# Row products of ctx from four buffers, expert weights loaded later, another order of the last pair's products

## What was changed

The row products of tiles 5 to 15 move into slots 8 to 11 and use four buffers, which lie where the left side of P1 lay until slot 7; tiles 0 to 4 keep the single buffer, one to a slot. SyncE's loads of the expert output weights (`load_bt`), before in slots 11 to 13, go behind the first ctx tiles of the pairs. ScalarE's list for pair 0 splits the expert input ahead of the ctx tile and weights. For the last pair, the first transposition of z goes ahead of P3 of the pair before, the products run in the order P1, P2, P7, P6, P5, P4, P3, and P1, P2 and P4 wait for fewer splits (`o_count` gives the place of a product in the order). The scores wait for the row products of their own pair, no longer for all.

```diff
+        cfree = [at(f"cfree{i}", 64 + 4 * i, [P, D]) for i in range(4)]
+        C_OF_SLOT = {1: (0,), 2: (1,), 3: (2,), 4: (3,), 6: (4,), 8: range(5, 9), 9: range(9, 13), 10: (13, 14),
+                     11: (15,)}
+        def c_rows(t):
+            return cbuf if t < 5 else cfree[(t - 5) % 4]
+        def o_count(p, m):
+            return 7 * p + 1 + ({P2: 1, P7: 2}.get(m, m) if p == NPAIR - 1 else m)
...
             def load_c(t):
-                if t > 0:
-                    sp.wait_ge(c_done, t)
-                sp.dma_start(cbuf[:], ctx[t * P:(t + 1) * P, :]).then_inc(c_in, 16)
+                sp.dma_start(c_rows(t)[:], ctx[t * P:(t + 1) * P, :]).then_inc(c_in[t % 4], 16)
...
-            C_SLOTS, c_tiles = (1, 2, 4, 6, 8, 9, 10), iter(range(1, NT))
             for s in range(NS):
-                for n in range(3 if s in (9, 10) else 2):
-                    t = next(c_tiles, None) if s in C_SLOTS else None
-                    if t is not None:
+                for t in C_OF_SLOT.get(s, ()):
+                    if 0 < t < 5:
+                        sp.wait_ge(c_done, t)
+                        load_c(t)
+                if s == 8:
+                    sp.wait_ge(sl_done, Q4 * 8)
+                    for t in range(5, 9):
+                        load_c(t)
+                if s in (9, 10):
+                    for t in range(4 * s - 27, min(4 * s - 23, NT)):
+                        sp.wait_ge(c_done, t - 3)
                         load_c(t)
...
                 if s == 11:
-                    sp.wait_ge(sl_done, Q4 * 11)
-                    load_bt(P1)
-                    load_bt(P7)
                     sp.wait_ge(c11_st, 32)
                     load_xs(0, 0)
                     load_xs(0, 1)
-                    sp.wait_ge(c_done, NT)
+                    sp.wait_ge(c_done, 5)
                     load_cn(0, 1)
                 if s == 12:
                     sp.wait_ge(ring_lo, 4 * (7 + P4) + 4)
                     load_cn(0, 0)
-                    sp.wait_ge(sl_done, Q4 * 12)
-                    load_bt(P2)
-                    load_bt(P6)
...
                     load_cn(1, 1)
-                    sp.wait_ge(sl_done, Q4 * 13)
-                    load_bt(P5)
-                    load_bt(P4)
+                    for m in (P1, P7, P2, P6):
+                        sp.wait_ge(sl_done, Q4 * 12)
+                        load_bt(m)
             sp.wait_ge(att_done, 1)
             load_cn(1, 0)
             sp.wait_ge(c12_set, 4 * NPR)
             store_c(NPR - 1, 1, a4).then_inc(c12_st, 16)
             sp.wait_ge(sl_done, Q4 * NS)
-            load_bt(P3)
+            for m in (P5, P4, P3):
+                load_bt(m)
...
                     if q >= 1:
-                        act.wait_ge(o_done, 7 * q)
+                        act.wait_ge(o_done, o_count(q - 1, P2))
...
                     act.wait_ge(zr_set, 2 * q + 2)
+                    if q >= 1:
+                        act.wait_ge(o_done, 7 * q)
                     copy(zs[:, ZA22, 0], zr[:, 1, 2:4], zc_hi)
...
-                if p + 2 < NPAIR:
+                if 1 <= p < NPAIR - 2:
                     split_cn(p + 2, 0)
-                if p == 0:
-                    split_bt(P5)
                 if p + 1 < NPAIR:
                     split_xnt(p + 1, 0)
                     normalize(p + 1, 1)
+                if p == 0:
+                    split_cn(p + 2, 0)
+                    split_bt(P5)
...
+                if 1 <= p < NPAIR - 2:
+                    split_cn(p + 2, 1)
+                if p + 1 < NPAIR:
+                    split_xnt(p + 1, 1)
                 if p == 0:
                     split_bt(P4)
                     split_bt(P3)
-                if p + 2 < NPAIR:
                     split_cn(p + 2, 1)
-                if p + 1 < NPAIR:
-                    split_xnt(p + 1, 1)
...
-                if s in C_SLOTS:
-                    c_column(next(c_tiles))
+                for t in C_OF_SLOT.get(s, ())[0:2]:
+                    c_column(t)
...
-                if s in C_SLOTS:
-                    c_column(next(c_tiles))
+                for t in C_OF_SLOT.get(s, ())[2:3]:
+                    c_column(t)
...
-                if s in (9, 10):
-                    c_column(next(c_tiles))
+                for t in C_OF_SLOT.get(s, ())[3:4]:
+                    c_column(t)
...
-            take_o12(NPAIR - 2)
             q = NPAIR - 1
             dve.wait_ge(zr_set, 2 * q + 1)
-            dve.wait_ge(o_done, 7 * q)
+            dve.wait_ge(o_done, o_count(q - 1, P2))
             dve.wait_ge(zc_hi, 4 * q + 1)
...
+            take_o12(q - 1)
+            dve.wait_ge(o_done, 7 * q)
             dve.wait_ge(zr_set, 2 * q + 2)
...
                 if p == 0:
                     pe.wait_ge(ident_in, 16)
-                    pe.wait_ge(c_done, NT)
                     pe.wait_ge(u2_set, Q4 * NPR)
...
+                pe.wait_ge(c_done, 2 * p + 2)
                 xt = xt0 if p == 0 else xt1
...
-                pe.wait_ge(zc_lo, 4 * p + {P1: 1, P7: 3, P2: 3, P6: 4, P5: 4, P4: 4, P3: 4}[m])
+                pe.wait_ge(zc_lo, 4 * p + {P1: 1, P7: 3, P2: 1, P6: 4, P5: 4, P4: 2, P3: 4}[m])
...
+                if p == NPAIR - 1:
+                    transpose_z(p, 0)
...
+            q = NPAIR - 1
+            pe.wait_ge(o12_set, q)
+            out_product(q, P1)
+            pe.wait_ge(o21_set, q)
+            out_product(q, P2)
+            pe.wait_ge(zr_set, 2 * q + 2)
+            out_product(q, P7)
+            pe.wait_ge(op1_set, q + 1)
+            out_product(q, P6)
...
```

More of the change, by code:

```diff
@@ L184, in gated_xattn_moe @@
         c11_st, c22_st, c21_st, c12_st = (sem(n) for n in ("c11_st", "c22_st", "c21_st", "c12_st"))
-        c_in, x_in, c_done, x_done, x1s_sum, x1s_mean = (
-            sem(n) for n in ("c_in", "x_in", "c_done", "x_done", "x1s_sum", "x1s_mean"))
+        c_in = sems("c_in", 4)
+        x_in, c_done, x_done, x1s_sum, x1s_mean = (
+            sem(n) for n in ("x_in", "c_done", "x_done", "x1s_sum", "x1s_mean"))
         gb_in, xt_in = sem("gb_in"), sem("xt_in")
@@ L875, in _ @@
                 if p >= 1:
-                    act.wait_ge(o_done, 7 * q + 1)
+                    act.wait_ge(o_done, o_count(q, P1))
                     if q >= 1:
@@ L885, in _ @@
                 if p >= 1:
-                    act.wait_ge(o_done, 7 * q + 2)
+                    act.wait_ge(o_done, o_count(q, P7))
                     if q >= 1:
@@ L898, in _ @@
                     normalize(p + 1, 1)
+                if p == 0:
+                    split_cn(p + 2, 0)
+                    split_bt(P5)
                 if 1 <= p < NPAIR:
-                    act.wait_ge(o_done, 7 * q + P5 + 1)
+                    act.wait_ge(o_done, o_count(q, P5))
                     if q >= 1:
@@ L1085, in c_column @@
             def c_column(t):
-                dve.wait_ge(c_in, 16 * (t + 1))
-                nc.vector.scalar_tensor_tensor(cbuf[:], cbuf[:], 1.0, v_bc[:], ALU.mult, ALU.mult,
+                dve.wait_ge(c_in[t % 4], 16 * (t // 4 + 1))
+                nc.vector.scalar_tensor_tensor(c_rows(t)[:], c_rows(t)[:], 1.0, v_bc[:], ALU.mult, ALU.mult,
                                                accum_out=c_cols[:, t:t + 1]).then_inc(c_done, 1)
@@ L1165, in take_o11 @@
             def take_o11(p):
-                dve.wait_ge(o_done, 7 * p + P2 + 1)
+                dve.wait_ge(o_done, o_count(p, P2))
                 dve.wait_ge(v11_set, p + 1)
@@ L1170, in take_ou2 @@
             def take_ou2(p):
-                dve.wait_ge(o_done, 7 * p + P6 + 1)
+                dve.wait_ge(o_done, o_count(p, P6))
                 dve.wait_ge(op1_set, p + 1)
@@ L1178, in take_o21 @@
             def take_o21(p):
-                dve.wait_ge(o_done, 7 * p + P4 + 1)
+                dve.wait_ge(o_done, o_count(p, P4))
                 dve.wait_ge(v21_set, p + 1)
@@ L1183, in take_o12 @@
             def take_o12(p):
-                dve.wait_ge(o_done, 7 * p + P3 + 1)
+                dve.wait_ge(o_done, o_count(p, P3))
                 dve.wait_ge(v12_set, 2 * p + 2)
                 tt(x_of(p, 0, 1), ps[:, o_banks(P3), :], x_of(p, 0, 1), ALU.add).then_inc(o12_set, 1)
-            C_SLOTS, c_tiles = (1, 2, 4, 6, 8, 9, 10), iter(range(NT))
             for s in range(NS):
@@ L1319, in _ @@
             own.done(tt(x_of(q, 1, 1), x_of(q, 1, 1), o_e[:], ALU.add))
-            dve.wait_ge(o_done, 7 * q + P5 + 1)
+            dve.wait_ge(o_done, o_count(q, P5))
             tt(x_of(q, 1, 1), x_of(q, 1, 1), ps[:, o_banks(P5), :], ALU.add).then_inc(o22_set, 1)
@@ L1512, in _ @@
             transpose_xn(0, 1)
-            for p in range(NPAIR + 1):
+            for p in range(NPAIR):
                 if p < NPAIR:
@@ L1574, in _ @@
                         pe.wait_ge(pt_lo, p + 2)
-                    transpose_z(p, 0)
+                        transpose_z(p, 0)
                     if p >= 1:
@@ L1578, in _ @@
```

(8 more changed lines are left out.)

## The program it belongs to

```python
def _L0_xattn_ref(text, features, Wq, bq, Wk, bk):        # 16 batches of 128 tokens
    Q = jnp.einsum('btx,dx->btd', text, Wq) + bq
    K = jnp.einsum('bpx,dx->bpd', features, Wk) + bk
    scores = jnp.einsum('btd,bpd->btp', Q, K) * scale
    attn = jax.nn.softmax(scores, axis=-1)
    return jnp.einsum('btp,bpd->btd', attn, features)

def _L0_ffn_ref(x, A_w, B_w, Wq_w, keys):                 # 64 experts of rank 8, top 16
    q = jnp.einsum('bsd,rd->bsr', x, Wq_w)
    scores = jnp.einsum('bsr,er->bse', q, keys)
    top_vals, top_idx = jax.lax.top_k(scores, TOP_K)
    top_w = jax.nn.softmax(top_vals, axis=-1)
    gate = jnp.sum(jax.nn.one_hot(top_idx, NUM_EXPERTS) * top_w[..., None], axis=-2)
    z = jnp.einsum('bsd,nd->bsn', x, A_w).reshape(..., NUM_EXPERTS, RANK)
    z_gated = (z * gate[..., None]).reshape(..., BOTTLENECK)
    return jnp.einsum('bsn,on->bso', z_gated, B_w) * SCALING

x = x + jnp.tanh(g_xattn[0]) * _L0_xattn_ref(_layernorm(x), ctx_4096, Wq, bq, Wk, bk)
x = x + jnp.tanh(g_ffn[0]) * _L0_ffn_ref(_layernorm(x), A_w, B_w, Wq_w, keys)
```

## The kernel as it stood

| | |
|---|---|
| median of 3 runs | 582.47 us (581.27 to 584.28) |
| profiled execution, its own time | 580.12 us, span 578.3 us, mean granted TensorE clock 0.96 |
| busy in the span | TensorE 526.3 us (91%), VectorE 357.2 (62%), ScalarE 276.3 (48%), GpSimd 264.0 (46%) |
| matmuls of the 14 slots (line 1386) | 672, 162.3 us busy, 18.4 us idle before them |
| row products of ctx on VectorE (line 1087) | 16, 23.7 us busy, mean 1.48 us, 24.0 us idle before them, all until the ctx load |
| load of a ctx row tile for them (512 KB) | median 3.3 us from issue to landing |
| store of a quarter to scratch (1 MB) | median 6.7 us |

### One profiled run, no edit

The page is one execution under the profiler, slowest core; times in us unless marked ns, Lnnn a source line. Parts: engine busy times, 40 slices in busy tenths (PEclk is TensorE's granted clock), DMA queues, the critical chain, the costliest instruction groups (busy, mean ns, idle before and its releaser), DMA issues.

```text
span 578.3 us, 7780 instructions
## 1 busy us (share of the span) xinstructions
PE 526.3 (91%) x2798; PEld 453.7 (78%) x2798; DVE 357.2 (62%) x756; ACT 276.3 (48%) x511; POOL 264.0 (46%) x209
## 2 busy tenths in 40 slices
PE   8999999999889498749969699999999999999857
PEld 7888888888668376538759599998989899989745
DVE  5977546587585345754664826665666747575256
ACT  6654136596746275102527553545463544544121
POOL 2322555455830000021827393866849392946450
PEclk9999999999989899789989989999999999999888
DMA  4469711157383733678688434180725436111012
GB/s 169 164 214 323 260 41 36 37 182 256 145 318 128 281 109 110 223 244 301 222 296 282 146 93 127 57 307 19 268 97 207 158 129 238 55 73 41 34 48 97
DMA packets 48565, 94.49 MB, mean 163 GB/s; under 512 B 2944, under 2 KB 21504, under 8 KB 48400
## 3 DMA queue, kind: packets, MB, share of 16 engines
q1 hardware_dynamic: 45936, 85.34, 42.4%
q10 hardware_dynamic: 2592, 8.66, 4.4%
HBM read 75.12 MB, written 18.87 MB: 163 GB/s over the span
## 4 chain that ended last, share of the span: by engine, by line
PE 54%; DMA 15%; DVE 12%; ACT 9%; issue 5%; POOL 4%; SPq 0%; DVEq 0%; POOLq 0%; ACTq 0%
PE ps L1354 15%; PE ps L1462 14%; PE ps L1481 10%; DMA xbuf<-in_x 7%; PE ps L1423 5%; PE ps L1386 3%; PE ps L1443 3%; DMA cbuf<-in_ctx 3%; ACT xbuf L699 3%; POOL xs L480 2%; PE ps L1452 2%; DMA g_scratch<-a 2%; ACT xbuf L704 2%; DVE cbuf L1087 1%; DMA cn_raw<-in_ctx 1%
## 5 line engine op out<-in xcount | busy, mean ns | idle before, releaser
L1386 PE MATMUL ps<-ring,lhs 128*128 128x512 f32 x672 | 162.3, 402 | 18.4 <-DVE ring L918 9.2
L1386 PEld LDWEIGHTS ps<-ring,lhs 128*128 128x128 f32 x672 | 129.6, 194 | 49.9 <-DVE ring L918 11.8
L1462 PE MATMUL ps<-art,xnt 128*128 128x288 f32 x768 | 110.4, 301 | 0.8 <-DVE xs L1115 0.8
L1462 PEld LDWEIGHTS ps<-art,xnt 128*128 128x128 f32 x768 | 105.6, 192 | 2.2 <-DVE xs L1115 1.6
L1481 PE MATMUL ps<-bt,zs 128*128 128x512 f32 x336 | 84.6, 401 | 8.2 <-DVE zs L918 5.7
L1354 PE MATMUL ps<-wq,wk 128*128 128x512 f32 x384 | 87.4, 389 | 1.0 <-ACT wq L634 1.0
L1354 PEld LDWEIGHTS ps<-wq,wk 128*128 128x128 f32 x384 | 71.9, 188 | 16.3 <-ACT wk L604 1.2
L1481 PEld LDWEIGHTS ps<-bt,zs 128*128 128x128 f32 x336 | 62.8, 192 | 21.3 <-issue 8.2
L480 POOL TENSOR_TENSOR cn<-cn_raw,cn 128x512 fp32r<-128x512 f32 x32 | 42.3, 1347 | 42.2 <-ACT cn L604 42.2
L480 POOL TENSOR_TENSOR a<-a,a 128x512 f32<-128x512 f32 x8 | 12.3, 1570 | 95.6 <-DVE a L918 95.6
L918 DVE TENSOR_TENSOR ring<-bq,ring 128x512 fp32r<-128x512 f32 x40 | 40.1, 1025 | 24.2 <-ACT ring L604 24.2
(11 more groups left out here) (144 smaller groups left out, 768.6 us busy)
## 6 DMA issues: line engine op xcount, KB each, us to landing
bq<-in_ctx_t SPq DMA_DIRECT2D x8, 1024.0 KB, 7.3
xbuf<-in_x ACTq DMA_DIRECT2D x16, 512.0 KB, 3.2
cbuf<-in_ctx SPq DMA_DIRECT2D x16, 512.0 KB, 3.3
g_scratch<-a SPq DMA_DIRECT2D x8, 1024.0 KB, 6.7
xt<-in_x_t SPq DMA_DIRECT2D x8, 1024.0 KB, 7.2
gb<-g_scratch SPq DMA_DIRECT2D x8, 1024.0 KB, 9.6
xs<-in_x SPq DMA_DIRECT2D x16, 512.0 KB, 4.3
cn_raw<-in_ctx SPq DMA_DIRECT2D x16, 512.0 KB, 8.6
```

The costliest lines, as they stand in the source:

```text
L1386: last = nc.tensor.matmul(ps[:, s % 2 * 4 + b, :], lhs[m][:, a, k, b * P:(b + 1) * P], ring[:, k, c, :], start=(k == 0 and q == 0), stop=( ...
L1462: last = nc.tensor.matmul(ps[:, 2 * i + h, 0:ZC], xnt[i][:, a, k, :], art[:, c, k, h, :], start=(n < 2), stop=(n >= 46))
```

## Expected

It took the kernel to be bound by TensorE, idle for about 52 of 578 us. Terms of 7 + 10 + 4 + 1 = 22 us off 582.5 gave 560.5 us, range 551 to 573.

## Measured

The kernel now needs 2.9% less time.

The changed kernel takes 565.32 us (median, 563.7 to 568.68) beside 582.03 us for the kernel before: ratio 0.9714, 95% interval 0.9662 to 0.9766, so 16.7 us less. The profiled execution after took 565.05 us (span 563.2), 15.1 us less than the one before.

A forecast was written before the change was run, and what follows sets the result against it.

The forecast's parts named there:

- The store of C21 goes out sooner, 7 us.: Slot 8: with fewer ctx loads queued ahead, the store leaves near 179 instead of 187.23 us; 7 us back.
- the third term: First ctx tile of the pairs: less traffic, ScalarE splits expert input earlier; 4 us together with the first transposes.
- Of the 17.6 us of waits for U2 and the ring, 10 come back; VectorE is close to full in slots 8 and 9.: Scores and ring entries: four buffers remove most waits, though slots 8 and 9 hold four products each; 10 of 17.6 us.
- Less traffic for the first ctx tile, and two splits of 0.95 us moved off the path: 4 us.: First pairs: late ctx load meets less traffic, expert input split before ctx tile and weight; 4 us with first transposes.
- The last pair gains only 1 us, because its bank is freed behind GpSimd.: Final pair's first product waits 5.7 us for its split; its bank's releasing addition waits for GpSimd; 1 us back.
- The way it could have gone wrong: Slots 8 and 9: four products each delay VectorE's ring, weights late for first expert outputs; 587 us, slower 0.03.

## Looking back

### Why the direction was right and the gain smaller than forecast

The forecast was 22 us less, 560.5 us; 16.7 us less came, 565.32 us, inside the range. The main cause of the gain is that VectorE, in slots 8 to 10, no longer waits for one ctx load after each row product. With a single buffer it waited 24.0 us in nine such waits, five of them, 14.5 us, in those slots, and as its list is in order, the splits of the ring, C11 and U2 (the sum that the first pair's scores wait for) stood behind them. In the trace with four buffers no wait for such a load is left, and U2 starts 12.5 us sooner. With the loads of tiles 8 to 15 left out of the kernel before, and their products run at their old places on old contents, it took 566.5 us where the kernel before took 582.2 (ratio 0.976, interval 0.972 to 0.981). That run also lost 4 MB of traffic, but the changed kernel, which moves all of it, starts the scores as early (247.1 and 247.6 us, 259.0 before).

Point by point:

- **"The store of C21 goes out sooner, 7 us."** The mechanism is right and the size of the term is wrong: about half a microsecond of the 7 came. The store was issued at 176.3 us, as soon as its data stood, in place of 187.2, and the addition that needs its buffer (it forms slot 8's right side) started 6.4 us sooner. But the forecast took VectorE's wait for this store as the last one in slot 8. ScalarE, which writes the high halves of the ring, works its list in order too, and between two ring entries of slot 8 it waits for an x tile. SyncE had just issued four ctx loads of 512 KB (from 193.81 us), and that x load, issued at 195.94, landed after 8.45 us in place of the median of 3.4. TensorE waited 6.0 us for the ring, and of 6.4 us 1.2 were left when slot 10's right side was formed, 0.7 of them older than any changed line. Without those four loads the x load landed in 3.28 us, the wait went, and the kernel took 559.9 us, 5.4 less: this is the largest part of the shortfall. That 559.9 lies so near the forecast of 560.5 is partly luck, as the third term below gave nothing and gains that no term named stood in for it. The x load comes from ScalarE's queue and the ctx loads from SyncE's. The Trainium skill, page "DMA: Bandwidth & Descriptors", section "Issuing engines are not separate DMA queues", says that transfers issued by either run on the same 16 DMA engines and interleave. The trace agrees: 8.45 us beside the four, 3.28 without them. The earlier store seems to have a price of the same kind, which that run leaves in: it landed at 185.2 us, but VectorE came to slot 8's right side only at 191.4, because a ring split ahead of it waited 8.2 us for ScalarE, and ScalarE for an x tile that was issued 2.1 us after the store and took 6.17 us (the x tile in its place took 3.06 before). No run tried this apart.
- **"Of the 17.6 us of waits for U2 and the ring, 10 come back; VectorE is close to full in slots 8 and 9."** Right in size: between the forming of slot 10's right side and U2 the lead grew from 1.21 to 12.45 us, by 11.2. Counted as waits of TensorE, the 8.4 us for U2 went, and those for the ring, without the new one of 6.0, are 6.4 in place of 9.2. VectorE was close to full only from that right side on: busy 20.6 of the 23.3 us from 211.0 to 234.3, but 1.0 of the 11 before them. Three more products than before stand in slots 8 to 11 (11 for 8), and VectorE's idle time moved: waits of its ring splits for ScalarE rose from 38.5 to 60.9 us, 10.4 of them the wait behind the late x tile.
- **"Less traffic for the first ctx tile, and two splits of 0.95 us moved off the path: 4 us."** Wrong step. That load took 6.31 us after and 6.29 before, so the weights had not slowed it. The splits only changed places: they still come before the scores of the third pair, and both are in the chain as before. From the start of the first pair's scores to that of the third's the lead grew by 1.5 us, but all of it while the first scores ran, in 3.89 us in place of 5.38, at a granted clock of 0.93 in place of 0.69; from their end to the third pair's it grew by nothing. That part belongs to the buffers: in the two profiled runs with four of them no wait for U2 stands before these scores, and they took 3.57 and 3.89 us; in the four with one they followed a wait of 3.0 to 9.5 us and took 5.38 to 6.59. With this part and the last pair's order alone the kernel took 580.6 us beside 582.2, ratio 0.9994 (0.9972 to 1.0015): at most 1.6 us, and possibly nothing.
- **"The last pair gains only 1 us, because its bank is freed behind GpSimd."** The reason was right, the size smaller still: the first product of the last pair waits 5.4 us against 5.7, now for that addition in place of the split, and from there to the end the lead grew 0.4 us.
- **The way it could have gone wrong** (VectorE's four products in a slot hold back the ring): the 6.0 us ring wait comes from the x load, not from the products; the longest ring wait without those loads was 2.5 us, with the products still run. The changed kernel's other ring waits from slot 8 on were 0.6 and 0.3 us and, in slot 10, 2.1 us for a split that stood behind two products. No wait of TensorE for the later weights is in the trace; their splits on ScalarE stand in the chain ahead of the third pair's scores, which wait 1.9 us.
- **Other reasons for the gain** do not give the bulk of it. Placing the last product behind U2 and letting the scores wait for their own pair only, with one buffer, gave 577.8 us of 582.2 (ratio 0.9915), 4.4 us: one load wait and one product less ahead of U2, so in the main a part of the same cause.

A further 1.4 us of lead came in the pairs, where the change does little: the last pass of 48 experts-in matmuls took 7.58 us before and 6.38 after, with a granted clock of 0.83 and 1.00 in those stretches. This goes with the execution and not with the change: in two other runs that kept the old order of the last pair the pass took 6.38 us (the last row product moved) and 7.74 us (the loads left out). Why the clock was lower in some was not tried.

### What to carry to other kernels

A single buffer costs most on an engine whose in-order list also holds work that others wait for: count the waits ahead of that work, not the busy time. When more buffers let loads go out together, look at which small load of another queue is due in the same microseconds, and whether the work that it feeds stands ahead of the critical list; here four loads issued together cost 5.4 us, about what the earlier store had gained. They had landed 14 to 16 us before their products ran (197.8 to 204.2 us, 213.5 to 218.2), and at least 8 us before the times at which those products run without the loads (208.2 to 213.0), so there was room to issue them later; no run tried that. Moving splits or loads within a stretch whose end needs them all gave nothing that could be seen here.

### What was not expected of the hardware

A 512 KB load on ScalarE's queue took 8.45 us, against a median of 3.4 in the same run, when 2 MB on SyncE's queue had been issued in the 2 us before it: the load issued later on another queue did not go ahead of them, and landed at 204.4 us, just after the last of the four (204.2). It takes no change of buffers for that: with one buffer and the last product moved, an x load issued within 1.0 us after 2.5 MB of other transfers took 8.51 us. The cost of an idle TensorE goes on after the wait. With 6.0 us idle in 200 to 210 us the granted clock was 0.84 in that stretch, and in the next 5 us, of the changed kernel:

```profile
210.00:215.00 5.00, 5.00 (x16) 3.96 (x15) 4.34 (x6) 4.20 (x9) 0.00 (x0) 0.65 0.16 34
```

The same 5 us of the changed kernel without the four loads, after a stretch with 1.5 us idle:

```profile
210.00:215.00 5.00, 3.62 (x16) 3.01 (x17) 4.80 (x9) 3.74 (x8) 0.00 (x0) 1.00 0.82 305
```

Sixteen matmuls took 5.00 us of busy time in the one and 3.62 in the other. The clock of 1.00 is the upper of TensorE's two levels, 2.4 GHz; 0.65 is the mean of a stretch that began at the lower, 1.2 GHz (0.50 from 208 to 212 us).
